# Experts' inverse roots raised on GpSimd, the sixth convolution between expert tiles, and the second group joined while rows are fetched

**Trace summary.** One profiled execution on the slowest core, in us unless ns is written; L12 is line 12 of the kernel. 1 busy time (PEld: TensorE's weight loads), 2 busy tenths in 40 slices (PEclk: granted clock), 3 DMA queues, 4 the chain that ended last, 5 costly groups with the idle time before them and its releaser, 6 DMA issues.

```text
span 539.8 us, 9196 instructions
## 1 busy us (share of the span) xinstructions
PE 455.6 (84%) x2698; PEld 324.5 (60%) x2698; DVE 389.9 (72%) x1094; ACT 271.3 (50%) x645; POOL 301.4 (56%) x285
## 2 busy tenths in 40 slices
PE   1899969899999999999975077969795989799975
PEld 1898969787889899899954032325341534244333
DVE  4998797125486786778886691979884898789871
ACT  0334673567757667666631063727362746364400
POOL 6110005654555565666202779898989898964700
PEclk9999998799999999999998566979997999899995
DMA  8993001167367447453062210101010101000001
GB/s 187 234 310 106 2 1 30 39 187 186 99 157 226 129 128 219 124 176 58 19 196 74 53 49 5 39 1 39 19 36 25 38 22 37 22 1 21 19 0 40
DMA packets 57903, 45.26 MB, mean 84 GB/s; under 512 B 9632, under 2 KB 54176, under 8 KB 57856
## 3 DMA queue, kind: packets, MB, share of 16 engines
q1 hardware_dynamic: 51248, 33.27, 21.2%
q0 software_dynamic: 4544, 9.32, 8.0%
q10 hardware_dynamic: 2064, 2.10, 1.2%
HBM read 35.17 MB, written 9.50 MB: 83 GB/s over the span
## 4 chain that ended last, share of the span: by engine, by line
PE 47%; POOL 25%; DVE 13%; issue 8%; DMA 2%; ACT 1%; SPq 1%; DVEq 1%; ACTq 0%; POOLq 0%
POOL w_sb L484 12%; PE psum L701 9%; PE psum L712 9%; POOL xg_all L523 5%; PE psum L795 4%; PE psum L564 4%; PE psum L565 3%; POOL rstd L506 2%; POOL big L523 2%; PE psum L799 2%; POOL toep L523 2%; PE psum L666 2%; PE psum L586 1%; DMA x_all<-in_x 1%; PE psum L688 1%
## 5 line engine op out<-in xcount | busy, mean ns | idle before, releaser
L449 POOL DMA_INDIRECT xt<-rows,source x62 | 60.2, 972 | 96.1 <-DVE source L1265 45.1
L484 POOL DMA_INDIRECT w_sb<-slots_out,pos x64 | 64.2, 1004 | 45.1 <-DMA slots_out<-xt 26.6
L701 PE MATMUL psum<-xT,mid 128*128 128x256 f32 x312 | 75.8, 387 | 1.4 <-ACT mid L948 1.0
L712 PEld LDWEIGHTS psum<-w_sb,mid 128*128 128x128 f32 x624 | 75.6, 192 | 2.0
L712 PE MATMUL psum<-w_sb,mid 128*128 x624 | 75.8, 275 | 0.0
L1399 DVE TENSOR_TENSOR toep<-psum,xn_all 128x1024 f32<-128x1024 f32 x32 | 38.8, 1219 | 39.0 <-PE psum L799 19.5
L948 ACT ACTIVATE mid<-psum,b_sb 128x256 f32<-128x256 f32 x156 | 61.6, 479 | 5.6 <-PE psum L701 2.0
L701 PEld LDWEIGHTS psum<-xT,mid 128*128 128x128 f32 x312 | 57.3, 194 | 8.6 <-issue 2.2
L564 PE MATMUL psum<-big 128*128 128x128 f32 (+5 forms) x224 | 46.6, 291 | 12.9 <-POOL big L406 11.9
L1319 DVE TENSOR_TENSOR xt<-psum,xt 128x256 f32<-128x256 f32 x31 | 13.1, 424 | 45.6 <-PE psum L712 40.4
L565 PE MATMUL psum<-big 128*128 128x128 f32 (+2 forms) x224 | 44.9, 284 | 0.0
(11 more groups left out here) (212 smaller groups left out, 998.7 us busy)
## 6 DMA issues: line engine op xcount, KB each, us to landing
big<-impulse_responses SPq DMA_DIRECT2D x4, 2048.0 KB, 10.8
toep<-impulse_responses SPq DMA_DIRECT2D x3, 2048.0 KB, 12.1
w_sb<-in_w SPq DMA_DIRECT2D x8, 512.0 KB, 8.5
slots_out<-xt SPq DMA_DIRECT2D x7, 512.0 KB, 4.3
x_all<-in_x SPq DMA_DIRECT2D x4, 512.0 KB, 6.4
rows<-xn_all SPq DMA_DIRECT2D x4, 512.0 KB, 5.7
toep<-impulse_responses ACTq DMA_DIRECT2D x1, 2048.0 KB, 8.1
out_x<-mid SPq DMA_DIRECT2D x8, 256.0 KB, 2.3
```

What stands on the lines that cost most here:

```text
L449: pool.indirect_dma_start(out=xt(j)[:, q, :], out_offset=None, in_=xn_dram.ap(), in_offset=bass.IndirectOffsetOnAxis(ap=source[:, MQ * j + ...
L484: pool.indirect_dma_start(out=dst[:, t, :], out_offset=None, in_=slots_out.ap(), in_offset=bass.IndirectOffsetOnAxis(ap=pos[:, k, t:t + 1] ...
L701: last = mm(bank[h][:, MW * c:MW * c + MW], w1s[:, j % 2, f:f + P], xT[:, j % 2, :], start=True, stop=True)
L712: last = mm(bank[2 + j % 2][:, P * q:P * q + P], hT[:, j % 2, c, P * q:P * q + P], w2_sb[:, bass.ds(e, 1), c, :].rearrange("p a d -> p (a ...
```

**Old kernel.**

- time, median of 3 runs: 543.57 us (543.46 to 543.7)
- the profiled execution: 541.59 us, span 539.8 us
- PE busy: 455.6 us (84%)
- DVE busy: 389.9 us (72%)
- POOL busy: 301.4 us (56%)
- ACT busy: 271.3 us (50%)
- chain that ended last, by engine: PE 47%, POOL 25%, DVE 13%, issue 8%
- largest line of that chain: POOL L484 (the gather of the stored rows), 12%

**Reference program.**

```python
xn = layernorm(x)
# layer 0: a state-space recurrence (run here as a convolution with its impulse response) and a mixture of experts
x = x + L0_attn(xn) + L0_ffn(xn)
xn = layernorm(x)
# layer 1: causal linear attention and a low-rank feed-forward
x = x + L1_attn(xn) + L1_ffn(xn)

def L0_attn(x):                      # recurrence, gate, then a layer norm
    xg = x * sigmoid(x @ Wg.T + bg)
    ys = scan(s = s A + xg_t B; y = s C + D xg_t)
    return layernorm(ys + xg, 1e-5) * gamma + beta

def L0_ffn(x):                       # 8 experts, each token goes to the best 2
    h = gelu(x @ w1[e] + b1[e])
    res = x + h @ w2[e] + b2[e]
    normed = (res - mean(res)) * rsqrt(var(res) + 1e-6)
    return sum over the 2 experts of gate * (normed * gamma[e] + beta[e])
```

**Modification.** The variances of the expert tiles are still aggregated on DVE (`spreads`), four tiles at a time and the last three together; POOL adds the epsilon and raises them to -1/2 with one `pow` (`expert_roots`, called after tiles 6, 10, ... 38 and once behind the loop), and `scaled` on DVE waits for it. The buffers of means and roots hold two batches. The sixth convolution (number 5) with its copies moves from behind the loop to after tile 30, and with it the load of the last Toeplitz block, which ACT issues; the banks and order of the last two convolutions change accordingly. ACT runs one `Exp` on a constant behind its last copy of the recurrence. The centring and joining of the second group stand on DVE directly behind those of the first, ahead of `outputs(0, 0)`.

```diff
@@ -46,7 +46,7 @@
 TB = 8
 MIDDLE = TILES * P // 2
 BATCHES = [(j, 4) for j in range(0, MTILES - 3, 4)] + [(MTILES - 3, 2), (MTILES - 1, 1)]
-CONV_AFTER = {7: 0, 11: 1, 15: 2, 20: 3, 25: 4}
+CONV_AFTER = {7: 0, 11: 1, 15: 2, 20: 3, 25: 4, 30: 5}
 REVERSE_AFTER = {2: 0, 3: 2, 4: 4, 5: 6}
 BACK_AFTER = {9: 0, 13: 1, 17: 2, 22: 3, 27: 4}
 ONE = 1
@@ -126,8 +126,9 @@
         sq = sb("sq", [P, TILES])
         mv12 = sb("mv12", [P, 3 * GT, 2])
         mv8 = mv12[:, 0:2 * GT, :]
-        mvm = sb("mvm", [P, 2 * GT, 2])
-        rsm = sb("rsm", [P, 2 * GT])
+        mvm = sb("mvm", [P, 4 * GT, 2])
+        rsm = sb("rsm", [P, 4 * GT])
+        vem = sb("vem", [P, 2 * GT])
         sts = sb("sts", [P, 2, 2 * GT, 6])
         rstd12 = sb("rstd12", [P, 3 * GT])
         rstd8 = rstd12[:, 0:2 * GT]
@@ -135,6 +136,7 @@
         ve12 = sb("ve12", [P, 3 * GT])
         minus_half = sb("minus_half", [P, 3 * GT])
         eps_sb = sb("eps_sb", [P, 1])
+        warm = sb("warm", [P, 1])
         xn = xt_sb[:, 0:2 * GT * D].rearrange("p (b q d) -> p b q d", b=2, q=GT)
         xnT = sb("xnT", [P, 2, GW])
         routing = sb("routing", [P, 7 * TILES * E])
@@ -260,6 +262,8 @@
         s_hid_ready = sem("hid_ready")
         s_o_done = sem("o_done")
         s_res_ready = sem("res_ready")
+        s_spread_ready = sem("spread_ready")
+        s_root_ready = sem("root_ready")
         s_st_ready = sem("st_ready")
         s_ssm_done = sem("ssm_done")
         s_y_ready = sem("y_ready")
@@ -457,6 +461,14 @@
                 rows = xt(j)
                 pool.tensor_tensor(rows, rows, eb2[:, bass.ds(e, 1), :].broadcast_to([P, MQ, D]), ALU.add).then_inc(s_xb_ready, 1)
 
+            def expert_roots(b, n):
+
+                pool.wait_ge(s_spread_ready, b + 1)
+                w = MQ * n
+                chain.mark(pool.tensor_scalar(vem[:, 0:w], mvm[:, 2 * GT * (b % 2):2 * GT * (b % 2) + w, 1], 1e-6, None, ALU.add))
+                chain.wait()
+                pool.tensor_tensor(rsm[:, 2 * GT * (b % 2):2 * GT * (b % 2) + w], vem[:, 0:w], minus_half[:, 0:w], ALU.pow).then_inc(s_root_ready, 1)
+
             pool.wait_ge(s_w_in, 16 * 12)
             pool.tensor_tensor(ebet, ebet, bet_bc[:, :].rearrange("p (a d) -> p a d", a=1).broadcast_to([P, E, D]), ALU.add)\
                 .then_inc(s_ebet_ready, 1)
@@ -469,6 +481,9 @@
                 if j + 4 < MTILES:
                     fetch(j + 4)
                 shift(j)
+                if j > 5 and j % 4 == 2:
+                    expert_roots(j // 4 - 1, 4)
+            expert_roots(MTILES // 4, 3)
 
 
             pool.wait_ge(s_l1_in, 144)
@@ -734,11 +749,10 @@
                 if j in BACK_AFTER:
                     back(BACK_AFTER[j])
 
-            convolve(5)
+            convolve(6)
+            back(5)
             pe.wait_ge(s_hid_ready, 2 * MTILES)
-            convolve(6, 0)
-            back(5)
-            convolve(7, 5)
+            convolve(7, 0)
             pe.wait_ge(s_xT_ready, MTILES)
             back(6, 4, 1)
             back(7, 7, 2)
@@ -970,18 +984,18 @@
                 if j in CONV_AFTER:
                     convolved(CONV_AFTER[j])
                     channels(CONV_AFTER[j] + 2)
+                    if CONV_AFTER[j] == 5:
+                        toeplitz(act, 7)
                 if j in BACK_AFTER:
                     recurred(BACK_AFTER[j])
 
-            convolved(5)
-            channels(7)
-            toeplitz(act, 7)
             act.wait_ge(s_o_done, MTILES)
-            convolved(6, 0, 1)
+            convolved(6, 5, 1)
             recurred(5)
-            convolved(7, 5, 2)
+            convolved(7, 0, 2)
             recurred(6, 4)
             recurred(7)
+            nc.scalar.activation(warm[:, :], eps_sb[:, :], ACT.Exp)
 
             def evicted(n, q):
 
@@ -1323,27 +1337,25 @@
                     last = v.bn_stats(sts[:, j // 4 % 2, MQ * (j % 4) + q, :], xt(j)[:, q, :])
                 chain.mark(last)
 
-            def roots(j, n):
-
-                chain.wait()
-                for i in range(MQ * (j % 4), MQ * (j % 4) + MQ * n):
-                    last = v.bn_aggr(mvm[:, i, :], sts[:, j // 4 % 2, i, :])
-                chain.mark(last)
-                chain.wait()
-                cols = slice(MQ * (j % 4), MQ * (j % 4) + MQ * n)
-                inverse_root(rsm[:, cols], mvm[:, cols, 1], 1e-6)
+            def spreads(j, n):
+
+                chain.wait()
+                for i in range(MQ * n):
+                    last = v.bn_aggr(mvm[:, 2 * GT * (j // 4 % 2) + i, :], sts[:, j // 4 % 2, i, :])
+                last.then_inc(s_spread_ready, 1)
 
             def scaled(j):
 
+                dve.wait_ge(s_root_ready, j // 4 + 1)
                 e = experts[j % 8]
                 row = lambda t: t[:, bass.ds(e, 1), :].rearrange("p a d -> p (a d)")
                 for q in range(MQ):
-                    i, rows = MQ * (j % 4) + q, xt(j)[:, q, :]
+                    i, rows = MQ * (j % 8) + q, xt(j)[:, q, :]
                     last = v.scalar_tensor_tensor(out=rows, in0=rows, scalar=mvm[:, i, 0:1], in1=row(egam), op0=ALU.subtract, op1=ALU.mult)
                 chain.mark(last)
                 chain.wait()
                 for q in range(MQ):
-                    i, rows = MQ * (j % 4) + q, xt(j)[:, q, :]
+                    i, rows = MQ * (j % 8) + q, xt(j)[:, q, :]
                     last = v.scalar_tensor_tensor(out=rows, in0=rows, scalar=rsm[:, i:i + 1], in1=row(ebet), op0=ALU.mult, op1=ALU.add)
                 last.then_inc(s_st_ready, 1)
 
@@ -1356,21 +1368,15 @@
                     responses()
                 if j > 3:
                     if j % 4 == 0:
-                        roots(j - 4, 4)
+                        spreads(j - 4, 4)
                     elif j % 4 == 1:
                         scaled(j - 5)
                         scaled(j - 4)
                     elif j < MTILES - 1:
                         scaled(j - 4)
-                    if j == MTILES - 2:
-                        scaled(j - 3)
-                    if j == MTILES - 1:
-                        scaled(j - 3)
-                        roots(j - 2, 2)
-                        scaled(j - 2)
-                        scaled(j - 1)
-            roots(MTILES - 1, 1)
-            scaled(MTILES - 1)
+            spreads(MTILES - 3, 3)
+            for j in range(MTILES - 5, MTILES):
+                scaled(j)
 
             def outputs(m, k):
 
@@ -1476,6 +1482,9 @@
             centred(0, 0)
             inverse_root(rstd8, mv8[:, :, 1], 1e-5)
             joined(0, 0)
+            centred(1, GT)
+            chain.wait()
+            joined(1, GT)
             outputs(0, 0)
             dve.wait_ge(s_x_added, 1)
             outputs(0, 1)
@@ -1483,9 +1492,6 @@
             layer_norm(lambda q: x_all[:, q, :], GT, mv8, rstd8[:, 0:GT], 1e-5)
             for q in range(GT):
                 v.tensor_scalar(xn[:, 0, q, :], x_all[:, q, :], mv8[:, q, 0:1], rstd8[:, q:q + 1], ALU.subtract, ALU.mult).then_inc(s_n_ready, 1)
-            centred(1, GT)
-            chain.wait()
-            joined(1, GT)
             outputs(1, 0)
             dve.wait_ge(s_x_added, 3)
             outputs(1, 1)
```

**Effect.** Faster: a run takes 0.96% less time than it did.

The changed kernel took 538.52 us (median of 4 executions, 537.56 to 538.77) against 543.52 us before on the same chip (543.41 to 543.7): a ratio of 0.9904, 95% interval 0.9887 to 0.9922, or 5.0 us less.

A forecast was written before the change was run, and what follows sets the result against it. The prediction took PE to bound the expert loop and DVE's roots, running alone, its end: -7.5 us for three batches, +1.93 for the convolution, +1.3 for power and copies, -4.3 in all, giving 539.3 us (range 538.2 to 541.2).

The forecast's parts named there:

- Nothing is won inside the loop: Late expert loop: PE busy all 28 us, DVE 23.48, so taking Newton steps off DVE there gains nothing by itself.
- The sum: End of loop: -7.5 us for three batches, +1.93 for the sixth convolution, +1.3 for POOL's power and ACT's copies; -4.3 us.
- The allowance of 1.3 us: What shows of POOL's power, 2.31 us for twelve columns and partly covered by scaling, and of ACT's extra loop copies.
- The 7.5 us: Loop end, PE finished: three batches of roots, 2.5 us each, leave DVE, bringing the first gather earlier.
- the convolution's earlier place: Sixth convolution, now ahead of the last tiles, delays them by its 1.93 us.
- the recurrence to end 5 to 6 us earlier: Recurrence behind the loop keeps up: its last Toeplitz block loads inside the loop; its end comes 5 to 6 us earlier.
- The early join and the early Exp: Second group's early joining fills a gap where DVE waits for gathers and shortens nothing; ACT's early Exp likewise.
- The other side: POOL, blocked on variances, is late; DVE waits ten times, then PE, some 0.7 us a batch: about 546.5 us; slower 0.04.

**Why the prediction was right.**

The forecast was 539.3 us, 4.3 us less than before, from DVE's relief around the last products of the experts; measured were 538.52 against 543.52 us, 5.0 us less. In the traces, counted from the third tile's first product to the first gather of the stored rows, 4.6 us less are seen.

**The main cause.** At the end of the loop DVE went through three batches of twelve dependent small instructions (the bit trick and the Newton steps), 2.5 us each, in which it scaled no row, and the gathers wait for the store of the last rows. With all roots on POOL the first gather follows the last product after 12.5 us instead of 19.1 us. When the roots alone were moved, the kernel took 537.1 us, with an interval of 0.983 to 0.997 of before; when only the last two batches were left on POOL and the eight before them were put back on DVE, it took 538.2 us, with the gather at the same place; when only the convolution was moved, the gather came 1.8 us later than before and the time was 544.5 us.

**Nothing is won inside the loop.** This step of the forecast held. From the third tile's first product to the end of the last expert product it took 166.15 us before and 166.16 us with the roots alone moved. Giving the eight inner batches back to DVE, 4.6 us of its time in a window of 28 us, moved the first gather by 0.02 us.

**The sum.** It was -7.5 us for three batches, +1.9 us for the convolution, +1.3 us for what would show of POOL's power and of ACT's copies. Measured: the stretch behind the last product became 6.6 us shorter, not 7.5 - 1.3 = 6.2, and the last product came 2.0 us later. The allowance of 1.3 us was mis-sized: POOL's powers of 1.67 and 1.35 us show as no wait on DVE at all, because rows of the batch before are scaled meanwhile, and for ACT's copies the 2.0 us leave at most 0.1 us beside the convolution's 1.93. The 7.5 us were mis-sized the other way. The forecast took all three batches to lie where PE has finished. In the trace of before the first of them ended at about 272.9 us, ahead of the last product's end at 273.88, so it counts only as far as it had delayed DVE, by about 1.5 us instead of 2.5: DVE's addition of the tile before the last started 0.3 us ahead of the last product's end before and 1.8 us ahead of it after. That the two errors nearly cancel is luck.

**The convolution was charged, but not credited.** The forecast took the convolution's earlier place as a plain delay of 1.9 us and expected the recurrence to end 5 to 6 us earlier. That end did come 5.9 us earlier (counted from the third tile's first product, DVE goes on to the recurrence after 179.44 instead of 185.36 us), but it was not needed: with the roots alone moved, DVE was still 0.43 us early for the fetched rows. What the step missed is the load that moves along with the convolution. With the roots alone moved, the load of the last Toeplitz block held back the stores of the last three batches of rows, and the last store took 3.2 us instead of 1.8; with that load left out it took 1.8 us and the gather came 1.4 us earlier. So beside the roots the move costs 2.0 us at the last product, gives back 1.4 us at the store, and is worth +0.6 us at the first gather; the times do not resolve so small a difference. The Trainium skill, "DMA: Bandwidth & Descriptors", section "Issuing engines are not separate DMA queues", says that DMAs issued by different engines run on the same 16 DMA engines and interleave; the trace agrees: SP's store of 512 KB took 6.0 us beside ACT's load and 3.6 us without it.

**The early join and the early Exp are worth nothing that shows.** The forecast put joining the second group early, and ACT's `Exp` on a constant, at nothing. This held: without both the kernel took 538.3 us. DVE waits for fetched rows either 5.72 and 0.32 us without the early join or 3.57 and 2.20 us with it.

**The other side did not come.** The forecast's strongest way to a slower kernel was POOL blocked on each batch of variances, with rows and roots late, and DVE and PE waiting for them. In the trace after, POOL does wait about 2 us for a batch in the loop:

```profile
241.11 0.24 POOL L468 TENSOR_SCALAR vem<-mvm 128x8 f32<-128x8 f32 x1 [2.02 <-DVE mvm L1344]
```

It raises the batch in 1.7 us and catches up over the next tiles. From 110 us on to the last product no wait of DVE or PE ends at POOL, and the waits of PE there come to 0.5 us, as before.

What stays open: the remaining 0.4 us between the 4.6 us at the gather and the 5.0 us of the times. It lies within the scatter of the stretch from the first gather to the end of the span, which took 245.6 to 248.1 us in seven traces. The change also joins the last two batches (two tiles and one) into one of three. No run did that on DVE without POOL; by the 2.5 us of a batch it would have taken some 2.5 us off, an estimate.

**What to carry to other kernels.**

When a loop is bound by one engine, look for another engine's work behind that engine's last instruction: the same small dependent steps that are free in the loop cost time at its end, and here it was enough to move those. Moving work to an engine with room cost nothing here, because rows of the batch before filled the time until the answer came. When a change brings stores forward, look which transfer is under way at the new time: it can hold back even a store that is issued behind it.

**What the runs showed of the hardware.**

A batch of twelve small DVE instructions that wait for each other took the same 2.5 us for two and for four columns (in the trace of before 286.49 to 288.99 and 281.12 to 283.63 us): about 0.2 us from the start of one to the start of the next, for eight columns too. The Trainium skill, "VectorE: DVE Perf Modes", section "The TRN2 errata — SBUF-src ops pay a fixed extra latency per instruction", says that VectorE instructions reading from SBUF run slower than their specification by a fixed cost each and not by a constant factor. The trace fits that, as far as it goes: its 0.2 us did not change from two to eight columns.

POOL's power is one instruction, and its time depends on the columns (of 128 rows): 1.35 us for six, 1.67 us for eight, 2.31 us for twelve, about 0.16 us a column more (one of eight columns took 2.42 us in the trace of before, the others there 1.68).

Three stores of 512, 256 and 128 KB, issued within 4 us of each other on one queue, took 3.6, 2.3 and 1.8 us to land. With a load of 2,048 KB from another engine's queue under way when the first two were issued, they took 6.0, 4.2 and 3.2 us.
